# Per-sample kernel weights multiplied and split by GpSimd instead of VectorE, for 15 of 16 pairs of images

## The chip, the cores and the metric

The kernel runs on the 8 NeuronCores of one Trainium2 chip. Each core is given all 32 images and makes 8 of the 64 output channels of the last convolution; the cores don't exchange data. The metric is the device time in microseconds of the slowest core. Engines are named as in the profile: PE is TensorE (PEld its weight loads), DVE is VectorE, ACT is ScalarE, POOL is GpSimd, SP is SyncE, which issues the DMAs.

## The reference

Two residual blocks run over `x` of shape (32, 64, 56, 56). Both begin with a group norm over 32 groups.

```python
def _L0_conv_ref(x, fc1_w, fc2_w, fc2_b, cog_weight, weight):
    pooled = x.mean(axis=(2, 3))
    h = jax.nn.relu(pooled @ fc1_w.T)
    kern = (h @ fc2_w.T + fc2_b).reshape(B, C, CH)
    cw = jnp.einsum('bct,otij->bocij', kern, cog_weight)
    dyn_w = jax.nn.sigmoid(cw) * weight[None]          # a 64x64x3x3 kernel for each image
    return jax.vmap(conv1)(x, dyn_w)                   # 3x3, padding 1

def _L1_conv_ref(...):       # deformable 3x3 convolution
    om = conv3x3(x, w_off) + b_off                     # 27 channels: dy, dx, mask of 9 taps
    sampled = jax.vmap(_bilinear)(x, py + dy, px + dx) * sigmoid(mask)
    y = einsum('nckhw,ock->nohw', sampled, w) + b
    ...                      # normalised over (0, 2, 3), scaled, shifted, relu

x = x + _L0_conv_ref(_gn(x), ...)
x = x + _L1_conv_ref(_gn(x), ...)
```

The change is in the line of `dyn_w`: the product of the sigmoid with the weight, for every image, and what the kernel does with it next.

## The kernel before, in words

Images go in 16 pairs; the two images of a pair fill partitions by their 64 channels each. An image of 56 rows is cut into 7 bands of 8 rows. The program is a software pipeline that is written out by hand: `steps()` gives (q, b) for q from -3 to 15 and b from 0 to 6, and in each such step every engine does the work of several pairs at different stages. In step (q, b):

- PE samples band b of pair q (`sample`, L583, eight half row pairs h = 0 to 7), spreads the column offsets of the next band g1 over the taps (`spread`, L560, at h = 1, 2, 3, 5, 7), makes the offsets of the band after it, g2 (`offset_tap`, L520), and convolves band b of pair q + 2 with its per-image kernels (`conv_tap`, L489). The small matmuls for the kernels of pair q + 3 stand in bands 2 to 5.
- DVE multiplies the samples by the row weights (`weigh`, L1035) and sums them (`total`, L1044), adds the convolution to the residual (L965), takes statistics, scales and clips the offsets (`offsets`, L998 and L1003), and forms row offsets (`rel` L1011, `far` L1014). In bands 5 and 6 it also makes the kernels of pair q + 3, one image in each band: `gate` (L942) multiplies sigmoid, weight and 16; `dyn_split` casts the product to f16 (L949), and writes the remainder to a second f16 half in three pieces (L956). At h = 1 stands the gate, at h = 2 the split.
- ACT evacuates, normalises and rounds: `b_high` (L731) writes the f16 high half of a quarter of the normalised image, twice in bands 2, 4, 5 and 6, at h = 2 and h = 5; `offset_high` (L754) the f16 high half of the offsets, at h = 7.
- POOL writes the low halves, in a fixed order in every step: `mask_rows` (L1267), `b_low` (L1250, two instructions, each after its `b_high`), `offset_low` (L1259, two instructions, each after ACT's `oh`), `a_low` (L1239).

Each engine runs its own queue in order; semaphores tie the queues. Three of these ties matter here. `spread` of a band at h = 1 waits for both `offset_low` of that band, which POOL does at the end of the step before (`oh_lo`). `offset_tap` with k = 0 waits for DVE's `far` of the band before. `conv_tap` waits for `dw_lo`, the last piece of the split, but that is asked for only in step (q + 1, 0), at h = 5 and later.

In the head of the program the image of pair 0 and then eight small tensors are loaded by SP's queue (`first_ld`, the weight `w0` last); DVE takes the statistics of pair 0 as soon as its image is there. The steps with q = -3 to -1 do no sampling.

Of the kernel before, what the change touches and what calls it, by code (L numbers as in the profile page):

```python
# [127 lines left out]
def build(nc, x, fc1t, fc2t, fc2b, cogt, w0t, wofft, boff, w1t, bias1, gamma, beta,  # L128
          ident_d, grp_d, sel_d, sel_all_d, ramp_d, rows_d, mix_d, tap_rows_d, image_rows_d, out):
    with ExitStack() as ctx:  # L130
# [6 lines left out]
        def sem(name):  # L137
# [80 lines left out]
        Cv, Ob, Zp, Db = (bank(n) for n in ("Cv", "Ob", "Zp", "Db"))  # L218
        Vs = [bank(f"Vs{i}") for i in range(4)]

        names = ("first_ld const_ld x1_st x2_st om_st zeroed zeroed_p setup_v "
                 "st1_v gn1_v gn1_pe gn1_a kern_pe kern_v cw_pe sig_a gate_v dw_hi dw_lo nrm1 a_hi a_lo "
                 "cv_pe res_v st2_v gn2_v gn2_pe gn2_a nrm2 b_hi b_lo "
                 "off_pe om_v omx_v oh_a oh_lo z_pe z_a pt_pe rel_v mask_a far_v abs_a tent_v wy_p "
# [197 lines left out]
        def _(pe):  # L422
# [42 lines left out]
            def conv_tap(q, b, k):  # L465
                bank = conv_bank(q, b)
                if k == 0:
                    pe.wait_ge(s["a_lo"], 2 * (CHUNKS * q + chunks(b)))
                    pe.wait_ge(s["dw_lo"], 2 * q + 2)

                    older = 1 if bank is not Cv or conv_bank(*divmod(BANDS * q + b - 1, BANDS)) is not Cv else 0
                    if BANDS * q + b > older:
                        pe.wait_ge(s["res_v"], BANDS * q + b - older)
                    if b == 0 and q >= 2:
                        pe.wait_ge(s["gn2_a"], q)
                    if b == 2 and 3 <= q + 1 < PAIRS:
                        pe.wait_ge(s["gn1_a"], q + 2)
                    if b == 3 and 3 <= q + 1 < PAIRS:
                        pe.wait_ge(s["kern_v"], q + 2)
                    if b in (4, 5) and 3 <= q + 1 < PAIRS:  # L480
                        pe.wait_ge(s["sig_a"], 4 * (q + 1) + 2 * (b - 3))
                n = BANDS * q + b
                if k == 0:
                    pe.wait_ge(awin_ld[n % 2], 64 * (n // 2 + 1))
                for part in range(1 if k // 3 == 1 else 2):
                    for i in range(2):
                        pixels = (awin[:, n % 2, i, :, k:k + W] if part and k < 3 else
                                  asp[:, i, BAND * b + k // 3:BAND * b + k // 3 + BAND, k % 3:k % 3 + W])
# [203 lines left out]
        def _(act):  # L692
# [182 lines left out]
        def _(dve):  # L875
# [63 lines left out]

            def gate(q, i):  # L940
                dve.wait_ge(s["sig_a"], 4 * q + 2 * i + 2)
                stt(out=sig[:, i, :], in0=sig[:, i, :], scalar=WSCALE1, in1=w0[:, :], op0=ALU.mult, op1=ALU.mult)\  # L942
                    .then_inc(s["gate_v"], 1)

            def dyn_split(q, i):
                dve.wait_ge(s["gate_v"], 2 * q + i + 1)
                if q >= 2:
                    dve.wait_ge(s["cv_pe"], BANDS * (q - 1))
                v.tensor_copy(dw[:, q % 2, i, 0, :], sig[:, i, :]).then_inc(s["dw_hi"], 1)  # L949
                dve.wait_ge(s["dw_hi"], 2 * q + i + 1)  # L950

                third = TAPS * C // 3
                lo = 64 * i
                for at, to, frm in ((slice(0, 128), 2, 2), (slice(lo, lo + 64), 0, 0), (slice(64 - lo, 128 - lo), 0, 1)):
                    frm = slice(third * frm, third * (frm + 1))
                    last = v.tensor_tensor(dw[at, q % 2, i, 1, third * to:third * (to + 1)], sig[at, i, frm],  # L956
                                           dw[at, q % 2, i, 0, frm], ALU.subtract)
                last.then_inc(s["dw_lo"], 1)

            def residual(q, b):  # L960
                dve.wait_ge(s["cv_pe"], BANDS * q + b + 1)
# [90 lines left out]
            def setup():  # L1052
# [15 lines left out]
                                        woff[at, 3 * row:3 * row + 3, 0, 0:CH], ALU.subtract)  # L1068
                v.tensor_tensor(w1[:, 1, :], w1_f[:, :], w1[:, 0, :], ALU.subtract).then_inc(s["setup_v"], 1)

            for c in range(7):
                stats1(0, c)
            stats1_sum(0)
            dve.wait_ge(s["first_ld"], 16 * NFIRST)
            for q, b, g1, g2 in steps():
                if (q, b) == (-2, 1):
                    setup()
# [3 lines left out]
                for h in range(2 * RPS):  # L1081
# [147 lines left out]
        def _(pool):  # L1229
# [33 lines left out]
            def mask_rows(g):  # L1263
# [71 lines left out]
```

## Time and profile before

| what | value |
|---|---|
| median of 3 runs | 1867.05 us (1866.6 to 1883.13) |
| profiled execution: its own time | 1880.71 us |
| its span, slowest core (core 4) | 1878.9 us; the other cores 1843.4 to 1871.6 us |
| busy: PE, DVE, ACT, POOL | 86%, 80%, 69%, 36% |
| granted TensorE clock, mean of core 4 | 0.940 |

Busy shares are means over the span. Every step has its own limit, so the reading goes by the timeline of steps 5 and 6 of one pair, where the changed instructions stand: each row there has the start and the length of a run of like instructions on one engine, and in brackets how long the engine stood idle before it and what ended that. "issue" there is idle time that no work recorded in the profile ended.

### The profile page before, as it was taken

What the parts mean: (1) busy time and instruction counts of PE and PEld (TensorE: products, weight loads), DVE (VectorE), ACT (ScalarE), POOL (GpSimd) and SP (SyncE); (2) the same over time, 40 slices, a digit from 0 to 9 for tenths busy, and PEclk for the clock granted to TensorE, in tenths of its full rate; (3) what the DMA queues carried; (4) which work ended last, traced back from release to release, by engine and by line L of the source; (5) the groups of instructions that cost most, each with busy time, mean ns of one, the idle gap of its engine ahead of it and who ended that gap; (6) DMA issues with size and microseconds to landing.
All of it is one profiled execution on the core that took longest, in us unless ns stands there. A gap on an engine that the chain in (4) does not pass through costs nothing.

```text
span 1878.9 us, 118939 instructions; the slowest of 8 cores (1843.4 to 1878.9 us)
## 1 busy us (share of the span) xinstructions
PE 1623.8 (86%) x53926; PEld 1140.9 (61%) x53926; DVE 1500.1 (80%) x2743; ACT 1298.2 (69%) x2280; POOL 678.0 (36%) x601
## 2 busy tenths in 40 slices
PE   4789999898889989889898998899899999887873
PEld 2456666566666666666666666666566666665652
DVE  6548888878888898878878887787878888777775
ACT  3468776777777777677777777677677778666652
POOL 6343343334333333333434333343334334222310
PEclk9879999899999999989999999999999999999885
DMA  5232232323223232222323222232222322211123
GB/s 153 56 105 58 68 90 57 86 59 89 59 68 88 60 88 61 76 70 69 88 58 89 63 84 64 67 81 62 84 55 68 91 69 57 61 44 54 43 57 100
DMA packets 113429, 136.20 MB, mean 72 GB/s; under 512 B 27345, under 2 KB 101521, under 8 KB 110869
## 3 DMA queue, kind: packets, MB, share of 16 engines
q1 hardware_dynamic: 112917, 128.52, 24.6%
q8 instruction: 426, 6.98, 1.7%
q14 instruction: 86, 0.70, 0.1%
HBM read 30.27 MB, written 44.96 MB: 40 GB/s over the span
## 4 chain that ended last, share of the span: by engine, by line
PE 70%; issue 12%; DVE 9%; ACT 2%; DVEq 0%; ACTq 0%
PE Vs L583 28%; PE Cv L489 15%; PE Ob L520 10%; PE Db L560 7%; PE Zp L537 4%; DVE prod L1035 4%; PE Ob L548 3%; PE Cv L462 1%; DVE yp L1044 1%; DVE dw L949 1%; PE Cv L451 1%; DVE rel L1011 1%; DVE dw L956 1%; DVE xa L965 1%; ACT dist L785 1%
## 5 line engine op out<-in xcount | busy, mean ns | idle before, releaser
L583 PE MATMUL Vs<-z,xw 32*56 32x48 f32 x32256 | 667.6, 220 | 105.5 <-issue 92.5
L583 PEld LDWEIGHTS Vs<-z,xw 32*56 32x56 f32 x32256 | 540.9, 132 | 310.0 <-issue 240.3
L1035 DVE TENSOR_TENSOR prod<-Vs,wy 120x432 f32<-120x432 f32 x896 | 507.5, 599 | 261.8 <-PE Vs L583 259.4
L785 ACT ACTIVATE dist<-Db 128x448 f32<-128x448 f32 (+1 forms) x560 | 280.9, 502 | 373.0 <-PE Db L560 368.4
L1044 DVE TENSOR_REDUCE yp<-prod 120x16 f32<-120x864 f32 x448 | 470.9, 1051 | 11.6
L489 PE MATMUL Cv<-asp,dw 128*64 128x448 f16 x2520 | 370.9, 375 | 10.6 <-DVE xa L965 4.5
L793 ACT ACTIVATE xw<-dist 128x448 f32<-128x448 f32 (+1 forms) x560 | 302.4, 540 | 17.8
L1250 POOL TENSOR_TENSOR bsp<-xn,bsp 64x784 f16<-64x784 f32 x128 | 211.9, 1655 | 275.9 <-ACT bsp L731 274.2
L520 PE MATMUL Ob<-bsp,woff 128*32 128x224 f16 x5376 | 233.6, 271 | 43.9 <-issue 43.4
L1239 POOL TENSOR_TENSOR asp<-xn,asp 64x784 f16<-64x784 f32 x128 | 207.7, 1623 | 171.8 <-ACT asp L731 165.7
L1259 POOL TENSOR_TENSOR oh<-omx,oh 64x224 f16<-64x224 f32 x224 | 135.8, 606 | 334.7 <-ACT oh L754 322.1
L1267 POOL TENSOR_TENSOR wy<-wy,mask 120x432 f32<-120x432 f32 x112 | 106.5, 951 | 371.2 <-DVE wy L1021 194.9
L560 PE MATMUL Db<-oh,sel 128*64 128x224 f16 x2016 | 211.4, 278 | 6.8 <-issue 3.7
L489 PEld LDWEIGHTS Cv<-asp,dw 128*64 128x64 f16 x2520 | 139.6, 112 | 104.1 <-issue 24.6
L520 PEld LDWEIGHTS Ob<-bsp,woff 128*32 128x32 f16 x5376 | 134.8, 97 | 74.0 <-issue 56.2
L731 ACT ACTIVATE asp<-xa,bi,sc 64x784 f16<-64x784 f32 x128 | 132.4, 1034 | 1.7
L731 ACT ACTIVATE bsp<-xa,bi,sc 64x784 f16<-64x784 f32 x128 | 132.4, 1034 | 1.6
L560 PEld LDWEIGHTS Db<-oh,sel 128*64 128x64 f16 x2016 | 80.8, 110 | 74.1 <-issue 57.3
L489 PE MATMUL Cv<-awin,dw 128*64 128x448 f16 x630 | 121.5, 379 | 1.7 <-issue 1.7
L754 ACT ACTIVATE oh<-omx 64x224 f16<-64x224 f32 x224 | 86.4, 386 | 36.6 <-DVE omx L1003 32.6
L537 PE MATMUL Zp<-w,bsp 128*32 128x72 f16 x7168 | 87.5, 202 | 16.7 <-issue 14.5
L520 PE MATMUL Ob<-bwin,woff 128*32 128x224 f16 x1344 | 96.4, 268 | 3.1 <-issue 3.1
(134 smaller groups left out, 1605.1 us busy)
## 6 DMA issues: line engine op xcount, KB each, us to landing
awin<-asp SPq DMA_DIRECT2D x448, 58.0 KB, 2.3
bwin<-bsp SPq DMA_DIRECT2D x448, 58.0 KB, 2.3
xa<-in_x SPq DMA_DIRECT2D x16, 1568.0 KB, 7.6
x<-xn SPq DMA_DIRECT2D x64, 392.0 KB, 3.4
offsets<-om SPq DMA_DIRECT2D x112, 112.0 KB
x_own<-xa SPq DMA_DIRECT2D x128, 24.5 KB
xa<-x_own SPq DMA_DIRECT2D x4, 784.0 KB, 10.3
out<-last_mem SPq DMA_DIRECT2D x8, 392.0 KB, 4.0
```

Of the source, the lines that this page charges most:

```text
L489: last = mm(bank[64 * i:64 * i + 64, 0:BPX], dw[:, q % 2, i, part, k * C:(k + 1) * C], pixels, start=(k + part == 0), stop=(k == TAPS - 1 ...
L520: last = mm(Ob[at:at + 32, 0:GPX], woff2[:, i, k, :] if paired else woff[:, k, part, :], pixels, start=(k + part == 0), stop=(k == TAPS - ...
L537: last = mm(Zp[at:at + 32, KO * r:KO * r + KO], bsp[:, i, 1 + ZG * j + r, col:col + BC], w1[:, part, :], start=(part == 0), stop=(part == 1))
L560: last = mm(Db[64 * i:64 * i + 64, GPX * n:GPX * n + GPX], sel[:, k, :], oh[:, g % 2, i, :], start=True, stop=True)
L583: last = mm(dst.rearrange("p (o k r) -> p o k r", o=OWN, k=TAPS)[:, :, k, :], xw[at:at + BC, g % 2, k, PXB * rp:PXB * rp + PXB], z[at:at + ...
L731: f(dst[lo:lo + 64, img, 1 + c * CROWS:1 + (c + 1) * CROWS, 1:1 + W], xa[lo:lo + 64, q % 3, c * CPX:(c + 1) * CPX].rearrange("p (r w) -> p ...
L785: f(dist[:, d % 3, :, :].rearrange("p a n -> p (a n)")[:, 0:n], Db[:, 0:n], ACT.Abs).then_inc(s["dist_a"], 1)
L793: f(xw[:, g % 2, first:first + n, :], dist[:, d % 3, 0:n, :], ACT.Relu, scale=-1.0, bias=1.0)\
L1035: v.tensor_tensor(prod[:, n % 2, i, :, :], Vs[u % 4][0:PXP, 0:m * OWN].rearrange("p (o m) -> p o m", o=OWN), wy[:, g % 2, 2 * rp + i, :, : ...
L1044: v.tensor_reduce(yp[:, q % 2, RPS * b + rp, :, :], prod[:, n % 2, :, :, :], AX.X, ALU.add)\
L1239: gp.tensor_tensor(asp[64 - lo:128 - lo, img, at, 1:1 + W], norm1_out(q, c)[lo:lo + 64, :].rearrange("p (r w) -> p r w", w=W), asp[lo:lo + ...
L1250: gp.tensor_tensor(bsp[64 - lo:128 - lo, img, at, 1:1 + W], xn2[lo:lo + 64, :].rearrange("p (r w) -> p r w", w=W), bsp[lo:lo + 64, img, at ...
```

## The change

For pairs 1 to 15 `gate` and `dyn_split` leave DVE's queue and stand in POOL's, in steps with b = 5 and 6, between `b_low` and `offset_low`. Pair 0 stays on DVE. The factor 16 is multiplied into `w0` once, by DVE in the head, ahead of the statistics of pair 0; for that DVE waits for `first_ld` before the statistics instead of behind them, and the gate becomes a plain product of two tensors. Each of the three pieces of the remainder now raises `dw_lo`, and POOL waits for each of its own instructions to end before it goes on, so those who wait for `dw_lo` count to three times as many.

```diff
                 if k == 0:
                     pe.wait_ge(s["a_lo"], 2 * (CHUNKS * q + chunks(b)))
-                    pe.wait_ge(s["dw_lo"], 2 * q + 2)
+                    pe.wait_ge(s["dw_lo"], 3 * (2 * q + 2))
...
             def gate(q, i):
                 dve.wait_ge(s["sig_a"], 4 * q + 2 * i + 2)
-                stt(out=sig[:, i, :], in0=sig[:, i, :], scalar=WSCALE1, in1=w0[:, :], op0=ALU.mult, op1=ALU.mult)\
+                v.tensor_tensor(sig[:, i, :], sig[:, i, :], w0[:, :], ALU.mult)\
                     .then_inc(s["gate_v"], 1)
...
+            dve.wait_ge(s["first_ld"], 16 * NFIRST)
+            v.tensor_scalar(w0[:, :], w0[:, :], WSCALE1, None, ALU.mult).then_inc(s["w0_v"], 1)
+            dve.wait_ge(s["w0_v"], 1)
             for c in range(7):
                 stats1(0, c)
             stats1_sum(0)
-            dve.wait_ge(s["first_ld"], 16 * NFIRST)
...
-                    if b in (5, 6) and h in (GATE_AT, SPLIT_AT) and is_pair(q + 3):
+                    if b in (5, 6) and h in (GATE_AT, SPLIT_AT) and q + 3 == 0:
                         (gate if h == GATE_AT else dyn_split)(q + 3, b - 5)
...
+            def gate(q, i):
+                pool.wait_ge(s["w0_v"], 1)
+                pool.wait_ge(s["sig_a"], 4 * q + 2 * i + 2)
+                gp.tensor_tensor(sig[:, i, :], sig[:, i, :], w0[:, :], ALU.mult).then_inc(s["gate_v"], 1)
+
+            def dyn_split(q, i):
+                pool.wait_ge(s["gate_v"], 2 * q + i + 1)
+                if q >= 2:
+                    pool.wait_ge(s["cv_pe"], BANDS * (q - 1))
+                gp.tensor_copy(dw[:, q % 2, i, 0, :], sig[:, i, :]).then_inc(s["dw_hi"], 1)
+                pool.wait_ge(s["dw_hi"], 2 * q + i + 1)
...
+                for n, (at, to, frm) in enumerate(pieces):
+                    frm = slice(third * frm, third * (frm + 1))
+                    gp.tensor_tensor(dw[at, q % 2, i, 1, third * to:third * (to + 1)], sig[at, i, frm],
+                                     dw[at, q % 2, i, 0, frm], ALU.subtract).then_inc(s["dw_lo"], 1)
+                    pool.wait_ge(s["dw_lo"], 3 * (2 * q + i) + n + 1)
...
                 if b in NORM2 and is_pair(q + NORM2[b][0]):
                     b_low(q + NORM2[b][0], NORM2[b][1])
+                if b in (5, 6) and 0 < q + 3 < PAIRS:
+                    gate(q + 3, b - 5)
+                    dyn_split(q + 3, b - 5)
                 if g2 is not None:
                     offset_low(g2)
```

POOL's queue before, from the end of the step (0, 5) to the start of (1, 0): `oh` is `offset_low`, `wy` is `mask_rows`, `bsp` is `b_low`, `asp` is `a_low`.

```order
L1259 TENSOR_TENSOR oh<-omx,oh 64x224 x2
L1267 TENSOR_TENSOR wy<-wy,mask 120x432
L1250 TENSOR_TENSOR bsp<-xn,bsp 64x14x56 x2
L1259 TENSOR_TENSOR oh<-omx,oh 64x224 x2
L1239 TENSOR_TENSOR asp<-xn,asp 64x14x56 x2
L1267 TENSOR_TENSOR wy<-wy,mask 120x432
```

The same stretch of POOL's queue now (`sig` is the gate's product, `dw` the two f16 halves):

```order
L1258 TENSOR_TENSOR oh<-omx,oh 64x224 x2
L1266 TENSOR_TENSOR wy<-wy,mask 120x432
L1249 TENSOR_TENSOR bsp<-xn,bsp 64x14x56 x2
L1273 TENSOR_TENSOR sig<-sig,w 128x576
L1279 CAST dw<-sig 128x576
L1286 TENSOR_TENSOR dw<-sig,dw 128x192
L1286 TENSOR_TENSOR dw<-sig,dw 64x192 x2
L1258 TENSOR_TENSOR oh<-omx,oh 64x224 x2
L1238 TENSOR_TENSOR asp<-xn,asp 64x14x56 x2
L1266 TENSOR_TENSOR wy<-wy,mask 120x432
```

Five instructions stand now between the second `bsp` and the first `oh` of step (0, 6), and in the same place of step (0, 5).

DVE's queue in the step (0, 5) before, from the row weights to the offsets (`prod` and `yp` are `weigh` and `total`):

```order
L1021 TENSOR_SCALAR wy<-rel 120x432
L1044 TENSOR_REDUCE yp<-prod 120x16
L942 SCALAR_TENSOR_TENSOR sig<-sig,w 128x576
L1035 TENSOR_TENSOR prod<-Vs,wy 120x432
L949 CAST dw<-sig 128x576
L956 TENSOR_TENSOR dw<-sig,dw 128x192
L956 TENSOR_TENSOR dw<-sig,dw 64x192 x2
L1035 TENSOR_TENSOR prod<-Vs,wy 120x432
L1044 TENSOR_REDUCE yp<-prod 120x16
L998 SCALAR_TENSOR_TENSOR om<-Ob,ramp 128x224
L1003 TENSOR_SCALAR omx<-om 128x224
```

The same stretch of DVE's queue now:

```order
L1018 TENSOR_SCALAR wy<-rel 120x432
L1041 TENSOR_REDUCE yp<-prod 120x16
L1032 TENSOR_TENSOR prod<-Vs,wy 120x432 x2
L1041 TENSOR_REDUCE yp<-prod 120x16
L995 SCALAR_TENSOR_TENSOR om<-Ob,ramp 128x224
L1000 TENSOR_SCALAR omx<-om 128x224
```

The same five instructions are gone here; nothing else has moved. PE's and ACT's queues hold the same instructions in the same order as before.

## Rows read from the trace of the kernel before

**Rows 1.** The page: span; busy us, share and instructions of each engine.
```profile
span 1878.9 us, 118939 instructions; the slowest of 8 cores (1843.4 to 1878.9 us)
...
PE 1623.8 (86%) x53926; PEld 1140.9 (61%) x53926; DVE 1500.1 (80%) x2743; ACT 1298.2 (69%) x2280; POOL 678.0 (36%) x601
```
**Rows 2.** The page: chain that ended last, share of the span by engine.
```profile
PE 70%; issue 12%; DVE 9%; ACT 2%; DVEq 0%; ACTq 0%
```
**Rows 3.** Groups by line, DVE: shapes, count | busy us, mean ns | idle before.
```profile
L949 DVE CAST dw<-sig 128x576 f16<-128x576 f32 x32 | 35.1, 1097 | 0.2
...
L956 DVE TENSOR_TENSOR dw<-sig,dw 64x192 f16<-64x192 f32 x64 | 26.6, 415 | 0.7
L942 DVE SCALAR_TENSOR_TENSOR sig<-sig,w 128x576 f32<-128x576 f32 x32 | 25.8, 805 | 5.0 <-ACT sig L703 5.0
L956 DVE TENSOR_TENSOR dw<-sig,dw 128x192 f16<-128x192 f32 x32 | 12.8, 399 | 1.1
```
**Rows 4.** Timeline, DVE, steps 5 and 6 of one pair: start us, length us.
```profile
761.14 0.60 DVE L1011 TENSOR_TENSOR rel<-Ob,rows 120x432 f32<-120x432 f32 x1
...
776.60 0.60 DVE L1011 TENSOR_TENSOR rel<-Ob,rows 120x432 f32<-120x432 f32 x1
777.11 0.30 DVE L1014 TENSOR_REDUCE far<-Ob 120x1 f32<-120x144 f32 x1
```
**Rows 5.** Timeline, PE, the same stretch and the step after.
```profile
761.34 0.38 PE L560 MATMUL Db<-oh,sel 128*64 128x224 f16 x4
...
775.53 0.38 PE L560 MATMUL Db<-oh,sel 128*64 128x224 f16 x4
...
777.51 0.28 PE L520 MATMUL Ob<-bsp,woff 128*32 128x224 f16 x4 [1.04 <-issue]
...
783.07 0.42 PE L583 MATMUL Vs<-z,xw 32*56 32x48 f32 x16 [2.37 <-issue]
...
792.36 0.38 PE L560 MATMUL Db<-oh,sel 128*64 128x224 f16 x4
...
800.95 0.37 PE L520 MATMUL Ob<-bsp,woff 128*32 128x224 f16 x6 [2.27 <-issue]
```
**Rows 6.** Timeline, POOL, the same stretch.
```profile
770.70 1.62 POOL L1250 TENSOR_TENSOR bsp<-xn,bsp 64x784 f16<-64x784 f32 x1 [2.91 <-ACT bsp L731]
773.01 1.29 POOL L1259 TENSOR_TENSOR oh<-omx,oh 64x224 f16<-64x224 f32 x2 [0.70 <-ACT oh L754]
...
787.68 1.70 POOL L1250 TENSOR_TENSOR bsp<-xn,bsp 64x784 f16<-64x784 f32 x1 [4.58 <-ACT bsp L731]
789.46 1.29 POOL L1259 TENSOR_TENSOR oh<-omx,oh 64x224 f16<-64x224 f32 x2
```
**Rows 7.** Single lines of POOL: duration ns min/median/max, first and last start us.
```profile
L1259 POOL TENSOR_TENSOR oh<-omx,oh x224: 602/606/615, 117.4 to 1824.9; 64x224 f16<-64x224 f32 x112
...
L1250 POOL TENSOR_TENSOR bsp<-xn,bsp x128: 1614/1621/2029, 91.4 to 1756.3; 64x784 f16<-64x784 f32 x128
```
**Rows 8.** Groups by line, POOL: a fill of one split half's shape.
```profile
L1272 POOL MEMSET woff<- 128x576 f16 x1 | 0.6, 582 | 0.0
```
**Rows 9.** Windows: PE, PEld, DVE, ACT, POOL busy, PEclk, DMA share, GB/s.
```profile
792.36:798.68 6.32, 5.10 (x181) 3.49 (x173) 5.29 (x14) 4.39 (x9) 2.69 (x3) 1.00 0.65 189
...
802.07:808.89 6.82, 6.82 (x128) 4.63 (x132) 2.94 (x6) 4.14 (x8) 1.21 (x2) 0.50 0.22 57
```
**Rows 10.** Timeline of the head: DVE, PEld, PE.
```profile
8.85 3.79 DVE L892 BATCH_NORM_STATS2 st<-xa 128x6 f32<-128x448 f32 x7 [5.61 <-DMA xa<-in_x]
...
13.14 0.50 PEld L436 LDWEIGHTS Cv<-mv,grp 128*128 128x128 f32 x2 [13.14 <-issue]
...
71.86 0.59 PE L489 MATMUL Vs<-asp,dw 128*64 128x448 f16 x2 [3.56 <-DVE dw L956]
```

More of the change, by code:

```diff
@@ L219, in build @@
         Vs = [bank(f"Vs{i}") for i in range(4)]
-        names = ("first_ld const_ld x1_st x2_st om_st zeroed zeroed_p setup_v "
+        names = ("first_ld const_ld x1_st x2_st om_st zeroed zeroed_p setup_v w0_v "
                  "st1_v gn1_v gn1_pe gn1_a kern_pe kern_v cw_pe sig_a gate_v dw_hi dw_lo nrm1 a_hi a_lo "
@@ L700, in sigmoids @@
                 if j == 0 and q:
-                    act.wait_ge(s["dw_lo"], 2 * q)
+                    act.wait_ge(s["dw_lo"], 6 * q)
                 act.wait_ge(s["cw_pe"], 4 * q + j + 1)
@@ L946, in dyn_split @@
                 dve.wait_ge(s["gate_v"], 2 * q + i + 1)
-                if q >= 2:
-                    dve.wait_ge(s["cv_pe"], BANDS * (q - 1))
                 v.tensor_copy(dw[:, q % 2, i, 0, :], sig[:, i, :]).then_inc(s["dw_hi"], 1)
@@ L955, in dyn_split @@
                     frm = slice(third * frm, third * (frm + 1))
-                    last = v.tensor_tensor(dw[at, q % 2, i, 1, third * to:third * (to + 1)], sig[at, i, frm],
-                                           dw[at, q % 2, i, 0, frm], ALU.subtract)
-                last.then_inc(s["dw_lo"], 1)
+                    v.tensor_tensor(dw[at, q % 2, i, 1, third * to:third * (to + 1)], sig[at, i, frm],
+                                    dw[at, q % 2, i, 0, frm], ALU.subtract).then_inc(s["dw_lo"], 1)
             def residual(q, b):
@@ L1269, in mask_rows @@
                 pool.wait_ge(s["wy_p"], g + 1)
+            def gate(q, i):
[8 more added lines that the diff above has]
+                pool.wait_ge(s["dw_hi"], 2 * q + i + 1)
+                third = TAPS * C // 3
+                lo = 64 * i
+                pieces = ((slice(0, 128), 2, 2), (slice(lo, lo + 64), 0, 0), (slice(64 - lo, 128 - lo), 0, 1))
+                for n, (at, to, frm) in enumerate(pieces):
+                    frm = slice(third * frm, third * (frm + 1))
+                    gp.tensor_tensor(dw[at, q % 2, i, 1, third * to:third * (to + 1)], sig[at, i, frm],
+                                     dw[at, q % 2, i, 0, frm], ALU.subtract).then_inc(s["dw_lo"], 1)
+                    pool.wait_ge(s["dw_lo"], 3 * (2 * q + i) + n + 1)
             gp.memset(woff2[:, :, :, :], 0.0)
```

## The prediction

> **What bounds the kernel now.** I began with the page. PE is busy for 1623.8 of 1878.9 us and DVE for 1500.1, while POOL works for 678.0 [rows 1]; the chain that ended last is PE for 70%, time without a recorded cause for 12%, DVE for 9% [rows 2]. So PE is the bound, DVE comes close behind, and POOL looks as if it had two thirds of its time to give. A mean says nothing of the steps where the moved work stands, so the timeline of steps 5 and 6 of one pair came next; I call them S5 and S6, and count from one `spread` of PE at h = 1 to the next. S5 is 775.53 - 761.34 = 14.19 us, S6 is 792.36 - 775.53 = 16.83 us [rows 5].
>
> In S5 DVE is the longer engine: its step runs from 761.14 to 776.60, 15.46 us [rows 4], against PE's 14.19. The reader is to see what that does next: DVE starts its next step late, its `far` ends at 777.11 + 0.30 = 777.41, and PE, which waits for `far` before its first offset tap, resumes at 777.51 after 1.04 us idle [rows 4, 5]. The view calls this idle time "issue", but the 0.10 us between the two rows and the wait in the code name the releaser. This is what the moved work costs today, some 1 us in each pair.
>
> Now POOL, in the same steps. In S5 its second `b_low` starts at 770.70, after 2.91 us of waiting for ACT, and ends at 772.32; the two `offset_low` end at 773.01 + 1.29 = 774.30 and PE wants them at 775.53. In S6 `b_low` ends at 789.38, `offset_low` at 790.75, and PE's spread comes at 792.36 [rows 5, 6]. So the slack of POOL's result is 1.23 us in S5 and 1.61 us in S6. POOL idles much, but it idles ahead of `b_low`, waiting for ACT; behind `b_low` it is in a hurry. That is the place where the five new instructions are put.
>
> **The change, part by part.** *Removed from DVE:* 30 of 32 gates, casts and remainders, that is 30/32 of 35.1 + 26.6 + 25.8 + 12.8 = 100.3 us [rows 3], so 94 us, or 3.1 us in each of 30 steps. It all lies beside PE's work but for what makes DVE late. On the path I count the 1.04 us for `far` in each pair. By how much S5 could shrink beyond that is bounded by 15.46 - 14.19 = 1.27 us; I take nothing of it, since PE's arrival no longer ends that step if POOL is later still, and POOL's `b_low` waits for ACT and not for DVE [rows 6].
>
> *Added to POOL:* for each image one product of 576 columns, one cast of 576, three subtractions of 192. Prices come from POOL's own two-input rows: 606 ns for 224 columns and 1621 ns for 784 [rows 7], that is 1.81 ns a column and 0.20 us fixed. The gate is then 0.20 + 576 x 1.81 ns = 1.24 us, a subtraction 0.55 us, three of them 1.64 us. No row shows a cast on POOL. It reads one operand and writes f16: more than a fill of the same f16 shape, 0.58 us [rows 8], less than the two-input 1.24 us. I take 0.70 us, near the fill, whose output is the same; the ends stay for the range. Each hand-over from one POOL instruction to the next that waits for it costs 1.29 - 2 x 0.606 = 0.08 us [rows 6, 7], five times 0.40 us. Together 1.24 + 0.70 + 1.64 + 0.40 = 3.98 us, with ends 3.86 and 4.52.
>
> By the rows, POOL needs 1.24 us for the gate that took DVE 0.80 us, and 0.55 us for a piece that took 0.41 [rows 3, 7]: 1.3 to 1.5 times as much. The Trainium skill (GPSIMD Engine Reference, Engine selection) speaks against the move more strongly: it puts two-input elementwise work at about twice VectorE's time, and one-input work at roughly line rate. By that the five would take some 5 us, an estimate from that page, and the sum below would rise by about 2.4 us in a pair; I go by the rows, because they are this kernel's shapes and types.
>
> *What waits for it, S5:* `b_low` ends at 772.32, the five end 3.98 us later at 776.30, the two `offset_low` after 0.08 + 1.29 us at 777.67, PE starts then, at 777.7 instead of 775.53: 2.2 us late. *S6:* everything in the step moves 2.2 us on, and the 1.04 us for `far` fall away, as DVE is then the one that waits. `b_low` ends at 789.38 + 2.2 - 1.04 = 790.5, `offset_low` 3.98 + 0.08 + 1.29 us later, and PE starts at 795.9 instead of 792.36. One pair is 3.6 us longer. Who stands behind the new work in POOL's queue: `offset_low` as counted, in S6 also `a_low`, and `mask_rows` of the next step. `a_low` is asked for by the normalisation at h = 3 of the next step, `mask_rows` by the samples of the band after; I cost both at nothing, under cover of that distance. The new `dw_lo` is asked for in the step after S6 at h = 5, half a step behind the remainder's end; nothing waits. The wait for `sig_a` was met one step before.
>
> *Two side effects of PE's standing.* First, PE idles in S6 for 2.37 us in the middle of one sample, with no wait in the code there, and for 2.27 us in the step after, in the middle of the offset taps [rows 5]. If its instructions come late there, a wait ahead of that lets them catch up. Between 0 and 2.37 us could come back in a pair; I take half, 1.2 us. Second, after that 2.27 us of idle time the granted clock falls from 1.00 to 0.50, from 2.4 to 1.2 GHz, for 6.82 us, in which PE does the work of 3.4 us [rows 9]. New stands of 2 to 4 us, twice in a pair, may bring the same, between 0 and 3.4 us in a pair (some such falls are already there and are only moved). I take 1.7 us, half of the row.
>
> *Head.* DVE's statistics of pair 0 start at 8.85 us today [rows 10] and would wait for the small loads. These had landed by 13.14 us, when PE, which waits for them too, loaded its first weights: 0 to 4.3 us later, I take 2. Against that stands PE's wait of 3.56 us for DVE's remainder of pair 1 at 71.86 us [rows 10], which goes to an idle POOL; I take 2 back. Sum nothing.
>
> **Sum.** A pair: 3.6 - 1.2 + 1.7 = 4.1 us. The steps (q, 5) and (q, 6) with kernels to make and offsets in flight are q = -1 to 12, 14 times: 57 us. The profiled execution took 1880.71 us and would take 1938 us. It stands 13.66 us above the median of the runs, 1867.05, so I forecast 1867 + 57 = 1924 us, 3% slower.
>
> **The rivals.** *Faster: POOL's delay stays hidden.* It decides at POOL's time for the five: below 1.23 us they end before PE asks, and then DVE's relief is all that counts, 1.04 us for `far` and up to 1.27 us of DVE's excess in S5, so 2.3 us x 14 = 32 us, 1835 us. For it: POOL's 64% of idle time [rows 1]. Against it: the fill alone takes 0.58 us, and three subtractions more than the whole slack by rows 7. The Trainium skill (Perfetto Trace Analysis, Optimizing Scalar/DVE Operations) holds that offloading from a saturated VectorE even to GPSIMD may make sense; by it this rival's 1835 us is the outcome; the trace bears it out in S5 alone, where DVE's 15.46 us outlast PE's 14.19. Chance 0.09.
>
> *No change: the stand is given back.* PE's idle time without a cause, 2.37 us in S6 and 2.27 us after [rows 5], goes entirely while PE stands for POOL, and the clock falls no oftener than now. A pair then changes by 3.6 - 4.64 = -1.0 us, 14 of them by -15 us; with only the 2.37 us it is 1.2 x 14 = +17 us. The middle is 1867 us. For it: the idle spots stand right behind the new waits. Against it: the wait that replaces them ends before the instructions in question are due, and a queue can hold only so much. Chance 0.13.
>
> *Slower by waits alone*, with no further fall of the clock and half the idle time back: 2.4 x 14 = 34 us, 1901 us. This is the lower part of my main case. *Slower by more:* the cast at 1.24 us adds 0.54 us in each of two steps, and the whole 3.4 us of the clock: 3.6 + 1.1 - 1.2 + 3.4 = 6.9 us, 97 us in 14, 1964 us. Together with the forecast these have 0.78.
>
> **Numbers.** The forecast is the likeliest case, 1924 us; its own range is 1886 to 1964. To leave out no more than 2 in 10 the range reaches down to the middle of the unchanged case: 1866 to 1962. A measurement of this kernel can't tell a change of under 1%, about 19 us. Faster by over 1%: the first rival and a small part of the second, 0.10. Within 1%: 0.12. Slower by over 1%: 0.78.
>
> **What would show it.** Right: PE's `spread` at the end of S5 and S6 waits for POOL's `oh` by name, for 2 us and more, in 13 or 14 pairs; POOL's five instructions take 3.9 to 4.5 us from the end of `b_low` to the start of `oh`; S5 is about 16.4 us and S6 18 us or more; the idle time for `far` in S6 is gone; DVE is busy for about 94 us less; half-clock stretches follow the new stands. Wrong: POOL's five take under 2 us, or S5 stays near 14.2 us; or S6 and the step after lose the 2.4 and 2.3 us of unexplained idle time and the pair as a whole stays at its length. If the pair is longer but PE doesn't wait for `oh`, the mechanism is another one.

## The result, and the profile after

The changed kernel took 1915.32 us (median of 4 runs, 1913.08 to 1939.63) against 1867.16 us for the kernel before on the same chip: 2.4% slower, ratio 1.024, interval 1.0179 to 1.0301. By medians that is 48 us. Executions in which one half of a chip was clocked lower, as in the one of 1939.63 us, are left out of this ratio and of those below. The profiled execution took 1913.08 us; against the 1880.71 us of the one profiled before, it is 32 us. The forecast was 1924 us, +57 us.

The page of the changed kernel, its span and its engines [answers to rows 1]:

```profile
span 1911.3 us, 118971 instructions; the slowest of 8 cores (1888.4 to 1911.3 us)
...
PE 1641.6 (86%) x53926; PEld 1156.5 (61%) x53926; DVE 1409.6 (74%) x2594; ACT 1299.4 (68%) x2280; POOL 784.7 (41%) x751
```

DVE has lost 90.5 us and POOL has gained 106.7. PE does the same 53926 matmuls and is busy for 17.8 us longer. What it waited for, from the table of PE's waits (line, what ended the wait; us in total, times, longest us), the kernel before first:

```profile
PE Vs L583 <- issue: 92.5, 108, 4.0
PE Ob L520 <- issue: 46.5, 59, 2.3
PE Cv L436 <- DVE mv L898: 13.2, 1, 13.2
...
PE Db L560 <- POOL oh L1259: 1.6, 1, 1.6
```

and the changed kernel:

```profile
PE Db L560 <- POOL oh L1258: 86.0, 30, 5.7
PE Vs L583 <- issue: 56.9, 75, 5.4
PE Ob L520 <- issue: 22.3, 36, 1.9
PE Cv L436 <- DVE mv L898: 17.5, 1, 17.5
```

The wait of `spread` for POOL's `oh` stood once in the whole program before, for 1.6 us; now it stands 30 times and costs 86.0 us. At the same time the idle time without a recorded cause, in samples (L583) and offset taps (L520), fell from 92.5 + 46.5 = 139.0 to 56.9 + 22.3 = 79.2 us. PE's idle time as a whole rose by only 14.6 us, from 1878.9 - 1623.8 = 255.1 to 1911.3 - 1641.6 = 269.7: 84 us of new waits for `oh` and 4 in the head, less 60 us of idle time without a cause and 14 us in smaller waits. With the 17.8 us of busy PE that makes the 32 us between the two executions.

The timeline of POOL in S5 and S6 of one pair (start us, length us, and in brackets the idle time before and what ended it) [answers to rows 6]:

```profile
779.80 1.63 POOL L1249 TENSOR_TENSOR bsp<-xn,bsp 64x784 f16<-64x784 f32 x1 [2.91 <-ACT bsp L731]
781.51 1.42 POOL L1273 TENSOR_TENSOR sig<-sig,w 128x576 f32<-128x576 f32 x1
782.99 0.66 POOL L1279 CAST dw<-sig 128x576 f16<-128x576 f32 x1
783.74 1.79 POOL L1286 TENSOR_TENSOR dw<-sig,dw 128x192 f16<-128x192 f32 x3
785.61 1.28 POOL L1258 TENSOR_TENSOR oh<-omx,oh 64x224 f16<-64x224 f32 x2
...
798.97 1.62 POOL L1249 TENSOR_TENSOR bsp<-xn,bsp 64x784 f16<-64x784 f32 x1 [5.05 <-ACT bsp L731]
...
804.76 1.28 POOL L1258 TENSOR_TENSOR oh<-omx,oh 64x224 f16<-64x224 f32 x2
```

and PE's `spread` at h = 1 at the ends of these steps [answers to rows 5]:

```profile
770.45 0.38 PE L560 MATMUL Db<-oh,sel 128*64 128x224 f16 x4
...
786.94 0.58 PE L560 MATMUL Db<-oh,sel 128*64 128x224 f16 x4 [2.75 <-POOL oh L1258]
...
806.10 0.38 PE L560 MATMUL Db<-oh,sel 128*64 128x224 f16 x4 [3.71 <-POOL oh L1258]
...
822.07 0.38 PE L560 MATMUL Db<-oh,sel 128*64 128x224 f16 x4
```

`b_low` ends at 779.80 + 1.63 = 781.43, `oh` starts at 785.61: the five take 4.18 us there with the last hand-over, as they do in S6 (804.76 - 800.59 = 4.17). `oh` ends at 786.89 and PE goes on at 786.94. S5 is 786.94 - 770.45 = 16.49 us, S6 806.10 - 786.94 = 19.16, S0 822.07 - 806.10 = 15.97.

### The profile page after: what moved, and what is told of

It is laid out like the page before. It is cut to its first block and busy times, and to the rows that moved or that the text cites. A ratio compares the mean times of both kernels' runs of the same rounds, so it can differ in the third digit from the quotient of the medians.

```text
span 1911.3 us, 118971 instructions; the slowest of 8 cores (1888.4 to 1911.3 us)
## 1 busy us (share of the span) xinstructions
PE 1641.6 (86%) x53926; PEld 1156.5 (61%) x53926; DVE 1409.6 (74%) x2594; ACT 1299.4 (68%) x2280; POOL 784.7 (41%) x751
## 5 line engine op out<-in xcount | busy, mean ns | idle before, releaser
L583 PE MATMUL Vs<-z,xw 32*56 32x48 f32 x32256 | 676.1, 223 | 69.6 <-issue 56.9
L583 PEld LDWEIGHTS Vs<-z,xw 32*56 32x56 f32 x32256 | 551.4, 135 | 277.3 <-issue 211.9
L489 PE MATMUL Cv<-asp,dw 128*64 128x448 f16 x2520 | 364.4, 369 | 9.5 <-DVE xa L962 4.2
L1249 POOL TENSOR_TENSOR bsp<-xn,bsp 64x784 f16<-64x784 f32 x128 | 207.6, 1622 | 283.0 <-ACT bsp L731 281.8
L793 ACT ACTIVATE xw<-dist 128x448 f32<-128x448 f32 (+1 forms) x560 | 302.4, 540 | 17.8
L560 PE MATMUL Db<-oh,sel 128*64 128x224 f16 x2016 | 220.6, 289 | 91.9 <-POOL oh L1258 86.0
L520 PE MATMUL Ob<-bsp,woff 128*32 128x224 f16 x5376 | 248.3, 285 | 20.9 <-issue 20.0
L520 PEld LDWEIGHTS Ob<-bsp,woff 128*32 128x32 f16 x5376 | 139.7, 101 | 52.4 <-issue 29.9
L489 PE MATMUL Cv<-awin,dw 128*64 128x448 f16 x630 | 118.2, 369 | 1.2 <-issue 1.2
L520 PE MATMUL Ob<-bwin,woff 128*32 128x224 f16 x1344 | 102.1, 287 | 2.3 <-issue 2.3
```

The source lines that it names most:

```text
L520: last = mm(Ob[at:at + 32, 0:GPX], woff2[:, i, k, :] if paired else woff[:, k, part, :], pixels, start=(k + part == 0), stop=(k == TAPS - ...
L560: last = mm(Db[64 * i:64 * i + 64, GPX * n:GPX * n + GPX], sel[:, k, :], oh[:, g % 2, i, :], start=True, stop=True)
L583: last = mm(dst.rearrange("p (o k r) -> p o k r", o=OWN, k=TAPS)[:, :, k, :], xw[at:at + BC, g % 2, k, PXB * rp:PXB * rp + PXB], z[at:at + ...
L793: f(xw[:, g % 2, first:first + n, :], dist[:, d % 3, 0:n, :], ACT.Relu, scale=-1.0, bias=1.0)\
L1249: gp.tensor_tensor(bsp[64 - lo:128 - lo, img, at, 1:1 + W], xn2[lo:lo + 64, :].rearrange("p (r w) -> p r w", w=W), bsp[lo:lo + 64, img, at ...
```

## Experiments

What was to be told apart: **the delay in POOL's queue** (the theory A of the expectations, the prediction's own mechanism) against a loss that comes with POOL's work wherever it stands or with the rest of the change; how much the relief of DVE is worth by itself; and how large the two side effects of PE's stands are, the clock and the idle time that comes back. The kernel before took 1886 to 1889 us on the chips of these runs, so ratios are compared, not times.

For each run's trace I also took the mean length of the steps over all cores and the pairs q = 1 to 12, from the starts of `spread` at h = 1 (first four columns; the sum is S0 to S6), and in the same steps PE's idle time other than waits for `oh`, and the time at a granted clock of 0.5, both in us per pair:

| kernel | S5 | S6 | S0 | sum | waits for `oh` | other idle | half clock | ratio |
|---|---|---|---|---|---|---|---|---|
| before | 14.33 | 16.86 | 17.49 | 109.16 | 0.0 | 10.0 | 7.3 | 1 |
| changed | 16.56 | 18.40 | 16.70 | 111.21 | 6.0 | 4.4 | 14.7 | 1.024 |
| changed, another chip | 16.61 | 18.37 | 16.69 | 111.93 | 5.6 | 5.0 | 15.1 | 1.0221 |
| no gate at all | 13.99 | 16.31 | 17.66 | 108.47 | 0.0 | 9.6 | 6.9 | 0.9962 |
| gate first | 13.97 | 16.41 | 17.78 | 108.58 | 0.0 | 9.4 | 7.6 | 0.9967 |
| gate first, head mended | 14.04 | 16.29 | 17.71 | 108.42 | 0.0 | 9.3 | 7.5 | 0.9931 |
| gate twice | 16.37 | 17.90 | 17.39 | 111.73 | 4.8 | 5.8 | 13.9 | 1.0251 |
| matmuls ahead of the wait | 16.65 | 17.55 | 16.12 | 110.53 | 0.8 | 7.2 | 4.8 | 1.0135 |
| cast and remainder on POOL | 15.14 | 16.25 | 16.75 | 108.65 | 2.1 | 7.7 | 7.3 | 1.0006 |
| remainder on POOL | 14.41 | 16.08 | 17.17 | 108.17 | 0.7 | 8.8 | 6.4 | 0.9966 |
| gate behind `oh`, head mended | 13.94 | 16.33 | 17.66 | 107.89 | 0.0 | 9.1 | 7.0 | 0.992 |

**1. The same five, at the start of the step.** POOL does the same work, before the step's `b_low` and not behind it.

```diff
             for q, b, g1, g2 in steps():
+                if b in (5, 6) and 0 < q + 3 < PAIRS:
+                    gate(q + 3, b - 5)
+                    dyn_split(q + 3, b - 5)
                 if g1 is not None:
                     mask_rows(g1)
                 if b in NORM2 and is_pair(q + NORM2[b][0]):
                     b_low(q + NORM2[b][0], NORM2[b][1])
-                if b in (5, 6) and 0 < q + 3 < PAIRS:
-                    gate(q + 3, b - 5)
-                    dyn_split(q + 3, b - 5)
```

> POOL's five instructions stand at the start of steps 5 and 6, ahead of mask_rows, instead of between b_low and offset_low; nothing else differs from the changed kernel. Theory A (offset_low comes late because the five stand behind b_low, 4.1 us against a slack of 1.2 and 1.6 us): PE no longer waits for POOL's oh at spread, S5 falls from 16.5 to 13 to 14.2 us, S6 from 18 to 15.5 to 17 us, the whole is faster than the kernel before by the relief of DVE, 1835 to 1860 us. Theory B (the work is too dear on POOL wherever it stands, or hinders DVE there): 1895 to 1915 us, as the changed kernel. Theory C (the head is to blame, where DVE's statistics now wait for the small loads): 1905 to 1915 us.

Measured: 1880.64 us, ratio 0.9967 (0.9937 to 0.9997). PE's waits in this kernel:

```profile
PE Vs L583 <- issue: 97.9, 115, 3.6
PE Ob L520 <- issue: 32.6, 44, 2.2
PE Cv L436 <- DVE mv L898: 21.2, 1, 21.2
...
PE Db L560 <- POOL oh L1258: 2.8, 4, 1.6
```

The wait for `oh` is down to 2.8 us in 4 waits, and with it the whole loss is gone, though POOL works as long as before. So the place in the queue makes the loss, not POOL's work. The gain expected beside it did not come: idle time without a cause is back at 130.5 us.

**2. The same, with the head put back.** `w0` is scaled behind the statistics of pair 0.

```diff
-            dve.wait_ge(s["first_ld"], 16 * NFIRST)
-            v.tensor_scalar(w0[:, :], w0[:, :], WSCALE1, None, ALU.mult).then_inc(s["w0_v"], 1)
-            dve.wait_ge(s["w0_v"], 1)
             for c in range(7):
                 stats1(0, c)
             stats1_sum(0)
+            dve.wait_ge(s["first_ld"], 16 * NFIRST)
+            v.tensor_scalar(w0[:, :], w0[:, :], WSCALE1, None, ALU.mult).then_inc(s["w0_v"], 1)
+            dve.wait_ge(s["w0_v"], 1)
```

> As gate_first, and DVE takes the statistics of pair 0 before it waits for the small loads and scales w0. Theory A: 0 to 4 us less than gate_first, since PE's first matmul came 4.3 us later in the changed kernel (17.46 against 13.17 us) but the lead was made up by 74 us. Theory C: back to the 1867 us of before from wherever gate_first stands, 30 to 45 us less than it.

Measured: 1876.65 us, ratio 0.9931 (0.9902 to 0.996). PE's first wait, 20.3 us in run 1, is 13.8 us, and the first `spread` starts at 114.5 us instead of 118.2 (means of the 8 cores). The intervals of runs 1 and 2 overlap, so the 3.7 us are the nearer measure of the head, but a rough one: each is of one execution, and run 3, whose head is that of the kernel before, has 117.2 against its 115.7.

**3. No gate at all.** The kernel before without gate and split of the pairs 2 to 15; later pairs are convolved with the kernels of pairs 0 and 1, so the output is another one. The two waits that count `dw_lo`, not shown here, stop at its last value, 4.

```diff
-                    if b in (5, 6) and h in (GATE_AT, SPLIT_AT) and is_pair(q + 3):
+                    if b in (5, 6) and h in (GATE_AT, SPLIT_AT) and 0 <= q + 3 < 2:
```

> The kernel before, without gate, cast and remainder for pairs 2 to 15 on any engine (their convolutions use the kernels of pairs 0 and 1). It shows what DVE's relief alone is worth. Theory A: 1835 to 1855 us, S5 about 13 to 14 us and S6 15.5 to 17 us, the 1.04 us wait for far gone; gate_first comes within 1% of it. Rival D (DVE's lateness costs nothing, PE's late instructions and the clock set these steps): 1860 to 1870 us.

Measured: 1880.66 us, ratio 0.9962 (0.9925 to 0.9998). This is what relieving DVE can bring when nobody takes the work: 0.4%, some 7 us. By the table S5 is 0.34 and S6 0.55 us shorter, S0 0.17 longer. The 1.04 us for `far` [rows 5] was not a price that one gets back whole: in S6 PE's idle time falls only from 2.9 to 2.4 us. PE's idle time in the middle of its own work stays:

```profile
PE Vs L583 <- issue: 107.5, 123, 3.7
PE Ob L520 <- issue: 28.8, 47, 1.9
```

**4. The work done twice.** The kernel before, DVE's queue untouched and the head as it was, and in POOL's queue at the changed kernel's place the same five instructions on scratch tiles (the product reads one tile twice and takes 1148 ns).

```diff
                     b_low(q + NORM2[b][0], NORM2[b][1])
+                if b in (5, 6) and 0 < q + 3 < PAIRS:
+                    twin_split(q + 3, b - 5)
                 if g2 is not None:
                     offset_low(g2)
```

> The kernel before with all of DVE's work kept, and the same five instructions on POOL in addition, on scratch tensors, between b_low and offset_low of steps 5 and 6. It shows POOL's delay alone. Theory A: PE waits for oh as in the changed kernel, S5 16.4 us, S6 18 to 19 us, the whole 1905 to 1930 us, the same as or a little above the changed kernel, because DVE's relief is worth nothing while PE stands for POOL. Theory C or any part of the change other than POOL's delay: 1867 us. Rival D': 1935 us and more, if DVE's relief was worth its 2 us in each pair in the changed kernel too.

Measured: 1931.05 us, ratio 1.0251 (1.0205 to 1.0298), as slow as the changed kernel, and with the same wait:

```profile
PE Db L562 <- POOL oh L1261: 72.3, 29, 5.8
```

POOL's half of the change is enough for the whole loss. Runs 1 and 4 together settle the mechanism: the five ahead of `oh` without DVE's relief lose 2.5%, DVE's relief without the five ahead of `oh` loses nothing.

**5. The changed kernel again**, on the chip of the runs 6 to 8, with no edit.

> The changed kernel once more, beside the other runs of this call on one chip: 1905 to 1925 us by every theory.

Measured: 1927.58 us, ratio 1.0221 (1.0182 to 1.0261), some 41 us.

**6. Twelve matmuls ahead of the wait.** In the steps where PE stands, it does useless f16 matmuls of 448 columns before it waits for `oh`, so that it works instead of idling.

```diff
-                if j == 0:
-                    pe.wait_ge(s["oh_lo"], 2 * g + 2)
                 if d:
                     pe.wait_ge(s["dist_a"], d)
+                if j == 0 and g % BANDS in (0, 1) and BANDS <= g < BANDS * (PAIRS - 2):
+                    for _ in range(12):
+                        mm(Db[0:64, 0:448], sel[:, 0, :], sel[:, 1:8, :], start=True, stop=True)
+                if j == 0:
+                    pe.wait_ge(s["oh_lo"], 2 * g + 2)
```

> The changed kernel, and PE does 12 more f16 matmuls of 448 columns on constants, about 2.3 us, ahead of its wait for oh at the two spreads of each pair where it stood for 2.5 to 3.8 us. The work of the program is unchanged and the filler fits into the stand. Theory E (the clock that falls after the stand is a part of the loss): half-clock time falls from about 14 to 8 us in a pair, the whole falls by 15 to 45 us, to 1870 to 1900 us. Rival F (the late oh alone sets the length of S5 and S6, and the clock's loss is hidden in it): S5 and S6 stay at 16.5 and 18 us and the whole at 1910 to 1920 us. If the filler itself costs time: over 1925 us.

Measured: 1910.86 us, ratio 1.0135 (1.0095 to 1.0175). The timeline of PE at two of the stands:

```profile
788.65 2.46 PE L558 MATMUL Db<-sel 128*64 128x448 f16 x12
791.47 0.38 PE L563 MATMUL Db<-oh,sel 128*64 128x224 f16 x4 [0.36 <-POOL oh L1261]
...
805.24 2.46 PE L558 MATMUL Db<-sel 128*64 128x448 f16 x12
808.74 0.38 PE L563 MATMUL Db<-oh,sel 128*64 128x224 f16 x4 [1.04 <-POOL oh L1261]
```

S5 is as long as in the changed kernel on this chip, 16.65 against 16.61 us. S6 is not: it is 17.55 against 18.37 us, because POOL's second `b_low` ends 11.98 us after the start of the step instead of 12.86 (means over all cores, q = 1 to 12). S0 is 0.57 us shorter too. Half-clocked time fell from 15.1 to 4.8 us per pair, and 0.86% of the time came back, 16 us or 1.2 us in each of 14 pairs. That is what the clock costs here net; PE's other idle time rose by 2.2 us at the same time, so that its gross price may be larger.

**7. Only cast and remainder on POOL**, the gate stays on DVE: 0.66 + 1.64 us and hand-overs, some 2.6 us, in the same place.

```diff
-                    if b in (5, 6) and h in (GATE_AT, SPLIT_AT) and q + 3 == 0:
-                        (gate if h == GATE_AT else dyn_split)(q + 3, b - 5)
+                    if b in (5, 6) and h == GATE_AT and is_pair(q + 3):
+                        gate(q + 3, b - 5)
+                    if b in (5, 6) and h == SPLIT_AT and q + 3 == 0:
+                        dyn_split(q + 3, b - 5)
...
                 if b in (5, 6) and 0 < q + 3 < PAIRS:
-                    gate(q + 3, b - 5)
                     dyn_split(q + 3, b - 5)
```

> DVE keeps the gate of every pair; POOL does cast and three subtractions, 2.6 us between b_low and offset_low. Theory A (only what exceeds the slack of 1.2 and 1.6 us counts): S5 15.1 us, S6 17 to 17.5 us, the whole 1880 to 1897 us. Theory B (in proportion to POOL's time, 2.6 of 4.1 us): 1897 us and more.

Measured: 1888.21 us, ratio 1.0006 (0.9976 to 1.0036), with

```profile
PE Db L560 <- POOL oh L1260: 29.3, 24, 4.2
```

**8. Only the remainder on POOL**, gate and cast on DVE: 1.9 us in the same place. The edit is that of run 7, with the cast taken to DVE too:

```diff
+            def dyn_high(q, i):
+                dve.wait_ge(s["gate_v"], 2 * q + i + 1)
...
+                v.tensor_copy(dw[:, q % 2, i, 0, :], sig[:, i, :]).then_inc(s["dw_hi"], 1)
...
-                gp.tensor_copy(dw[:, q % 2, i, 0, :], sig[:, i, :]).then_inc(s["dw_hi"], 1)
```

> DVE keeps gate and cast of every pair; POOL does the three subtractions alone, 1.9 us between b_low and offset_low. Theory A (only what exceeds the slack counts): S5 14.5 us, S6 16.5 to 17 us, hardly a wait for oh, the whole 1860 to 1880 us. Theory B (in proportion, 1.9 of 4.1 us): 1889 us.

Measured: 1883.75 us, ratio 0.9966 (0.9941 to 0.9991), with

```profile
PE Db L560 <- POOL oh L1268: 13.9, 21, 3.5
```

Runs 8, 7 and 5 are a series: some 1.9, 2.6 and 4.1 us of POOL work per step ahead of `oh` give 0.7, 2.1 and 5.6 us of waits in a pair and ratios of 0.9966, 1.0006 and 1.0221. It is no straight line through zero: in S5 only what exceeds the room counts. That room is 775.53 - 772.32 - 0.08 - 1.29 = 1.84 us by the rows [rows 5, 6]. On the mean it is 1.89 us: 0.65 from the end of `b_low` to the start of `oh` and 1.29 from the end of `oh` to the `spread`, less 0.05 that this last hand-over takes anyway. It is not the 1.23 us that the prediction calls the slack, because POOL's `oh` stood for 0.70 us behind `b_low` waiting for ACT, and the new work fills this idle time first. From the end of `b_low` to the start of `oh` the three kernels need 1.96, 2.69 and 4.18 us, which is 0.07, 0.80 and 2.29 us beyond 1.89; S5 grew by 0.08, 0.81 and 2.28 us.

For S6 the expectations of runs 7 and 8 missed: 17 to 17.5 and 16.5 to 17 us, measured 16.25 and 16.08, less than the 16.86 of the kernel before. There the end of `b_low` itself moves: it comes 12.18 and 12.49 us after the start of the step, against 13.56 before (means). Short waits displace idle time that was there anyway (other idle 10.0, 8.8, 7.7 us before and in runs 8 and 7, against 9.6 without a gate), and are followed by no more half-clocked time than before (6.4 and 7.3 us).

**9. The five behind `oh`, and the head put back** as in run 2 (that hunk is not shown again).

```diff
+                if g2 is not None:
+                    offset_low(g2)
                 if b in (5, 6) and 0 < q + 3 < PAIRS:
                     gate(q + 3, b - 5)
                     dyn_split(q + 3, b - 5)
-                if g2 is not None:
-                    offset_low(g2)
                 if b in NORM1 and is_pair(q + NORM1[b][0]):
```

> As gate_first_head, but POOL's five instructions stand right behind offset_low of steps 5 and 6 instead of at the start of these steps: two calls of the changed kernel change places, and DVE takes the statistics before it waits for the small loads. Theory A (only what stands between b_low and offset_low counts): the same as gate_first_head, 0.99 to 0.997 of the kernel before, no wait for oh. A rival (what stands behind oh delays a_low in step 6 and mask_rows of the next step, and somebody waits for these): over 1.00 of the kernel before, with waits for asp, wy or ACT's xn that gate_first_head does not have.

Measured: 1872.63 us, ratio 0.992 (0.9886 to 0.9954), the best of all versions: 0.8% faster than the kernel before and some 3% faster than the changed one. POOL's timeline in one S6 of this kernel:

```profile
775.76 1.62 POOL L1249 TENSOR_TENSOR bsp<-xn,bsp 64x784 f16<-64x784 f32 x1 [7.03 <-ACT bsp L731]
777.45 1.29 POOL L1258 TENSOR_TENSOR oh<-omx,oh 64x224 f16<-64x224 f32 x2
778.82 1.41 POOL L1273 TENSOR_TENSOR sig<-sig,w 128x576 f32<-128x576 f32 x1
780.29 0.67 POOL L1279 CAST dw<-sig 128x576 f16<-128x576 f32 x1
781.04 1.80 POOL L1286 TENSOR_TENSOR dw<-sig,dw 128x192 f16<-128x192 f32 x3
```

`oh` follows `b_low` at once and ends at 778.74; PE asks for it at 781.03, and the five end at 782.84, when PE is in the next band. PE waits 1.9 us for `oh` in the whole program, as the table of its waits has it:

```profile
PE Db L560 <- POOL oh L1258: 1.9, 2, 1.7
```

The interval of this run overlaps that of run 2, so whether start or end of the step is the better place is open.

## Why the prediction came out as it did, step by step

**The place of the wait was right.** PE waits for POOL's `oh` by name, 30 times. Of these 28 are the ends of S5 and S6 in the 14 pairs that were named, 3.1 us on the mean; the other two come to 0.5 us together. Runs 1 and 4 show the cause. The size of the slack was wrong in S5, 1.23 us where the room is 1.84. The sum for S5 did not use it, as it counts on from the end of `b_low`; the condition of the first rival did.

**The price of the five together was right to 3%,** with errors of both signs in its parts. The groups of POOL in the changed kernel (count; busy us, mean ns; idle before):

```profile
L1273 POOL TENSOR_TENSOR sig<-sig,w 128x576 f32<-128x576 f32 x30 | 42.5, 1417 | 6.6 <-ACT sig L703 4.4
L1286 POOL TENSOR_TENSOR dw<-sig,dw 64x192 f16<-64x192 f32 x60 | 32.6, 543 | 4.7
L1279 POOL CAST dw<-sig 128x576 f16<-128x576 f32 x30 | 19.9, 663 | 1.9
L1286 POOL TENSOR_TENSOR dw<-sig,dw 128x192 f16<-128x192 f32 x30 | 16.5, 549 | 2.4
```

The gate takes 1.42 us (forecast 1.24), the cast 0.66 (0.70, on the side of the fill), a subtraction 0.54 (0.55), and the five with their five hand-overs 785.53 - 781.43 = 4.10 us (3.98). The line through POOL's two known widths held for the subtractions and was 0.18 us short for the gate, whose output is f32 on 128 partitions, where the known ones are f16 on 64. Why is open: in run 4 the same product, with one tile as both inputs, took 1148 ns. The rule of the Trainium skill (GPSIMD Engine Reference, Engine selection), two-input work at about twice VectorE's time, is nearest for the gate, 1417 ns against 805 [rows 3], 1.8 times, and too high for the subtractions, 1.3 to 1.4 times. The 5 us estimated from it were 0.9 too many, and they left out the hand-overs, which the 3.98 has in it.

**S5 came out as worked out, S6 partly by luck.** Means over all cores: S5 16.56 us (forecast 16.4), S6 18.40 (18.2). DVE is relieved of 90.5 us (94). `far` no longer holds PE in S6: in the pair above DVE writes it long before it is wanted, in

```profile
783.87 0.30 DVE L1011 TENSOR_REDUCE far<-Ob 120x1 f32<-120x144 f32 x1
```

three microseconds before the `spread` at 786.94. S5 and S6 are longer by 2.23 + 1.54 = 3.77 us, forecast 3.6. But S6 was worked out as if only `far` could move its `b_low`, by 1.04 us. On the mean `b_low` ends 12.90 us after the start of S6 instead of 13.56, 0.66 us earlier, and that is the sum of more terms: `far`, PE's idle time that went, and the half-clocked time that came (4.2 us in S6, 1.2 before). In run 6, where 0.1 us of S6 is half-clocked, it ends at 11.98. So the 18.40 is near the forecast because terms that the forecast left out largely cancel.

**The term that was mis-sized is the idle time that comes back.** I took half of the 2.37 us of S6, 1.2 us in a pair. By the traces almost all of it goes, and in both steps: PE's idle time other than waits for `oh` fell from 2.87 to 0.29 us in S6 and from 2.51 to 0.14 us in S0. What comes back in S0, 2.4 us, counts in full. What comes back in S6 counts in part: POOL's result sets the end of that step, and PE stands longer for it (3.40 us on the mean, against 2.64 at the end of S5), but `b_low`, which the result follows, comes earlier when PE gets on faster, as above. No run splits this gain from the clock's loss in S6; the 1.54 us hold both. The bounds had been 0 and 2.37, and that the 2.4 us of S0 equal the upper one is luck, as the bound was the idle time of S6. With 2.4 in place of 1.2 the sum of a pair is 3.6 - 2.4 + 1.7 = 2.9 us, and of 14 pairs 41 us instead of 57. S5, S6 and S0 together measured 2.23 + 1.54 - 0.79 = 2.98 us, and 2.99 in run 5. Runs of the changed kernel gave 48 us (ratio 1.024) and 41 (1.0221). The other four steps were 0.93 us shorter in the first trace and 0.21 in that of run 5; why is not shown.

**The clock was there, at somewhat less than the 1.7 us per pair.** Windows of the pair above (length us, then PE, PEld, DVE, ACT, POOL busy, PEclk, DMA share, GB/s) [answers to rows 9]: the stand at the end of S5, the stretch behind it, the rest of S6 up to PE's arrival, the stand at its end, and the stretch behind that.

```profile
783.55:786.94 3.39, 0.64 (x64) 0.52 (x56) 1.78 (x4) 0.00 (x0) 2.94 (x6) 0.94 0.30 73
786.94:793.10 6.16, 6.16 (x172) 4.15 (x172) 2.38 (x4) 4.16 (x7) 1.75 (x2) 0.50 0.19 69
793.10:802.40 9.30, 9.29 (x354) 6.79 (x352) 7.54 (x13) 8.32 (x14) 4.11 (x4) 0.99 0.17 43
802.40:806.10 3.70, 0.01 (x2) 0.01 (x2) 1.79 (x5) 0.00 (x0) 3.25 (x6) 1.00 0.45 102
806.10:812.00 5.90, 5.90 (x146) 4.07 (x150) 3.16 (x7) 3.75 (x7) 4.19 (x3) 0.58 0.67 253
```

After each stand the granted clock is at 0.50 of full speed, 1.2 GHz, for some 6 us (in the last window it falls shortly after PE has begun again). Half-clocked time per pair doubled, from 7.3 to 14.7 us. PE's busy time rose by 17.8 us, 1.3 us in each of 14 pairs; run 6 gave 1.2 us back. Both are net of other changes.

**The head was a miss that cost little here.** The statistics of pair 0 start at 13.15 us instead of 8.85 [rows 10], 4.3 us later, the whole of the upper bound; so they do on four cores, and on the other four they start at 16.90. DVE waits for the loads and then needs 1.73 us for the scaling, on those four 3.73, which I had left out. On all eight cores it ends 311 to 313 ns after one of POOL's fills, which end at 12.80 and 16.56 us there, as the casts of the last section do behind an instruction of POOL.

```profile
11.39 1.73 DVE L1069 TENSOR_SCALAR w<-w 128x576 f32<-128x576 f32 x1 [8.14 <-DMA w<-in_w0t]
13.15 3.79 DVE L892 BATCH_NORM_STATS2 st<-xa 128x6 f32<-128x448 f32 x7
```

In the changed kernel it can't be seen further on: the first `spread` comes at 120.7 us (mean of the cores), and in run 4, whose head is that of the kernel before, at 121.6, as PE's first stand for POOL's `oh` ends in that `spread` in both. Only where POOL is out of the way does it show, the 3.7 us of run 2. PE's wait of 3.56 us for the remainder of pair 1 is gone from the table of waits, as forecast.

**The rivals.** *No change, the stand given back*, had its mechanism right: 4.95 us of idle time went. It failed because half of that lay ahead of a step end that POOL sets, where it counts in part, and because the clock fell more often. *Faster* had 32 us for DVE's relief; run 3 puts the whole of it at 7 us, and even with POOL's work quite hidden (run 1) the kernel gains 0.3%. DVE outlasting PE in S5 [rows 4, 5] was read rightly but is no price: when DVE's part is gone (run 3), PE is idle for 0.14 of the 13.99 us, so its own work fills the step. The Trainium skill (Perfetto Trace Analysis, Optimizing Scalar/DVE Operations) holds that an offload from a saturated VectorE even to GPSIMD may make sense; run 3 shows how little it had to win here, and run 9 that with another order it wins it.

**What is not shown.** Why PE idles for 2 to 3 us in the middle of its own work. The traces tie the end of these stops to the packets of the instruction queue (426 in each kernel, every 4.3 us in the one before). Of the 98 stops of over 0.8 us that core 4 of the kernel before has under "issue", 82 end between 1.25 and 1.6 us after the end of such a packet, and 38 of 41 in the changed kernel; of moments taken at random 8% would. It would explain why a stand gives the time back, that instructions go on arriving while PE waits. But no run here changed the packets: that late instructions cause the stops is argued, not shown.

## What to carry to other kernels

Price work that is moved at its place in the receiving engine's queue: the slack is the time from the end of the work ahead of the new one to the moment the next result is wanted, less what that result itself takes (here 1.8 and 1.6 us, with 64% idle time on the engine), and the same five instructions cost 2.2% ahead of a wanted result and gain 0.8% together with a mended head behind it. A busy engine's relief is worth what the next limit leaves, and an experiment that simply leaves the work out measures it. When a wait is added, look at which step ends are set by the new wait: idle time given back behind them is worth its full length, and ahead of them only as much as it brings that wait's own end forward.

## What the runs showed of the hardware beyond that

The cast of 576 columns from f32 to f16 took DVE 449 to 1519 ns, and POOL 662 to 665 ns every time (duration ns minimum/median/maximum, first and last start us; kernel before, then changed):

```profile
L949 DVE CAST dw<-sig x32: 449/1362/1519, 24.8 to 1552.6; 128x576 f16<-128x576 f32 x32
L1279 POOL CAST dw<-sig x30: 662/662/665, 65.9 to 1588.0; 128x576 f16<-128x576 f32 x30
```

DVE's spread comes from POOL's work. In S5 and S6 of the pair of rows 4 to 6, the kernel before:

```profile
766.60 1.50 DVE L949 CAST dw<-sig 128x576 f16<-128x576 f32 x1
...
784.11 0.45 DVE L949 CAST dw<-sig 128x576 f16<-128x576 f32 x1
```

```profile
766.16 1.62 POOL L1250 TENSOR_TENSOR bsp<-xn,bsp 64x784 f16<-64x784 f32 x1 [0.62 <-ACT bsp L731]
...
781.08 2.02 POOL L1250 TENSOR_TENSOR bsp<-xn,bsp 64x784 f16<-64x784 f32 x1
```

The cast of S5 starts while `b_low` runs and ends at 768.10, 0.32 us after `b_low`; that of S6 starts with POOL idle and takes 0.45 us. So it is in all 256 casts of the 8 cores: 164 start with more than 0.15 us of an instruction of POOL still to run, and every one of them ends 314 to 320 ns after that instruction; the other 92 take 449 to 462 ns. The Trainium skill (SBUF — State Buffer, Who interferes with whom) says that DVE and GpSimd can block each other at a port pair that they share; these traces agree with it. With POOL idle DVE is the faster engine for this cast, 449 against 662 ns, and at the median the slower one, because most casts stood until POOL was done. Some 19 of the 94 us that the change took off DVE were such standing: 30/32 of 35.1 - 32 x 0.45 us.
